# Block 1's transform to taps in two latitude halves of 64, for all four sequences at once

## The diff under test

Block 1's 128 latitudes are split in two parts of 64 (called quarters in the code, Q = 64). The 64 steps become 16 for latitudes 0 to 63, 16 for latitudes 64 to 127, and 32 for block 2 as before. A step of the first two kinds still reads 1 MB, now of 16 orders by 64 latitudes, and runs 32 sum matmuls of 64 columns in place of 16 of 128. From the load of z to the taps (z, dft, nx, xt, k, q, v) units 0 and 1 are now one part of 64 latitudes each for all 4 sequences, and the carry of the convolution runs from part to part; from the grams on, the units are pairs of sequences by 128 latitudes as before, and wait for the later part. Block 2 is done by units as before. The stores of z and its loads follow the parts, with pieces of 256 bytes in place of 512. The wait of the table loads for the first load of z is gone, outputs of block 1 are stored in two pieces per tile, and the list ORDER is new.

```diff
@@ -27,6 +27,8 @@
 HALO = TAPS - 1
 HP = P // 2
 LEVELS = 7
+Q = P // 2
+QUARTERS = P // Q
 
 A_UP, W_UP, H_UP = 64.0, 256.0, 16.0
...
 GROUPS = 4
 GROUP = P // GROUPS
 R = 2 * SEQS
-SLOTS = 2
-H_STEPS = NLAT // (GROUPS * SLOTS)
-L_STEPS = BLOCKS * H_STEPS
-L_PAIRS, H_PAIRS = L_STEPS // 2, H_STEPS // 2
+Q_STEPS, H_STEPS = NLAT // 16, NLAT // 8
+L_STEPS = QUARTERS * Q_STEPS + H_STEPS
+L_PAIRS, Q_PAIRS = L_STEPS // 2, Q_STEPS // 2
 LEGENDRE_BANKS = (4, 5)
 T_RING, S_RING = 3, 2
 X_CUTS = [0, 32, 96, 176, ORDERS]
...
@@ -57,19 +58,19 @@
 
 
 ORDER = """
-L m L L setup m L m L L L m L L m m m L m L L m m L L L m m m L L L L m L m m L L L L m L L m L a L L m m a m L a a L a L a a a
-z.0 a dft0.0 a dft1.0 nx.0 L m a L xt.0 a L k0.0 ba.0 L k1.0 L a z.1 sk.0 bb.0 q0.0 q1.0 a L decay.0 sq.0 L v0.0 L v1.0 L ss.0 L a
-sv.0 kk.0 L a vt.0 norm.0 gk.0 qk.0 L gate1.0 t0.0 gq.0 L ct1.0 L tct1.0 lb.0 a dft0.1 ct2.0 L a tct2.0 a dft1.1 ct3.0 L nx.1 L
-cr.0 gate0.0 tct3.0 xt.1 ct4.0 L k0.1 tct4.0 ba.1 L k1.1 ct5.0 bb.1 q0.1 tct5.0 L q1.1 sk.1 sq.1 L L v0.1 ct6.0 L decay.1 tct6.0
-cr.1 v1.1 w0.0 w1.0 L a oa.0 o.0 L ss.1 og.0 L qk.1 kk.1 ot.0 norm.1 gq.1 L lb.1 gk.1 m L sv.1 h0.0 L L t0.1 h1.0 ln.0 m L vt.1
-ct1.1 L ny.0 gate0.1 tct1.1 yt.0 ct2.1 z.2 m gate1.1 tct2.1 m dft0.2 dft1.2 ct3.1 tct3.1 F nx.2 ct4.1 tct4.1 xt.2 F ct5.1 ba.2
-k0.2 k1.2 sk.2 tct5.1 bb.2 q0.2 q1.2 ct6.1 decay.2 tct6.1 v0.2 F v1.2 w0.1 w1.1 m o.1 kk.2 sq.2 oa.1 qk.2 sv.2 og.1 ss.2 m d
-norm.2 z.3 gq.2 gk.2 gate0.2 F m lb.2 dft0.3 d ot.1 m vt.2 r.2 h0.1 d t0.2 m h1.1 ct1.2 F tct1.2 ln.1 dft1.3 gate1.2 ct2.2 F
-tct2.2 nx.3 F d ct3.2 xt.3 F tct3.2 d m ba.3 k0.3 bb.3 ct4.2 m k1.3 tct4.2 q0.3 q1.3 d decay.3 v0.3 ct5.2 sk.3 d tct5.2 F sq.3
-ny.1 ct6.2 v1.3 tct6.2 d m F w0.2 w1.2 m ss.3 sv.3 F o.2 oa.2 kk.3 lb.3 qk.3 norm.3 d gate1.3 gk.3 og.2 gq.3 ot.2 yt.1 gate0.3 F
-h0.2 d t0.3 F d F h1.2 ct1.3 F vt.3 tct1.3 d ct2.3 F ln.2 d tct2.3 F d ny.2 ct3.3 d F tct3.3 d F d F ct4.3 d F tct4.3 F yt.2 ct5.3
-d r.3 tct5.3 F d ct6.3 F d tct6.3 d w1.3 w0.3 F o.3 oa.3 og.3 F d d ot.3 F h0.3 F d F h1.3 d ln.3 F ny.3 d F d F d F yt.3 d d F F
-d d F d F d F d F F d d F F d F d d F d E d d
+setup L m m L a a L L m a a L a L L L L m L a m a L L L L L L a a m L L L m a z.0 a m L L dft0.0 m L m dft1.0 L L a L nx.0 xt.0 m
+m k0.0 L k1.0 L m m q0.0 q1.0 L L sk.0 v0.0 m m L sq.0 L L v1.0 m L m z.1 m m dft0.1 dft1.1 L L m nx.1 m L cr.0 xt.1 L k0.1 ba.0
+k1.1 L bb.0 L sk.1 q0.1 q1.1 a a L sq.1 ss.0 v0.1 L kk.0 a decay.0 a L v1.1 sv.1 L L norm.0 qk.0 gk.0 t0.0 gate1.0 L ct1.0 sv.0 L
+lb.0 L tct1.0 gq.0 a ct2.0 a a L tct2.0 ct3.0 L cr.1 ba.1 gate0.0 L tct3.0 bb.1 ct4.0 decay.1 vt.0 tct4.0 L ct5.0 L tct5.0 ct6.0 L
+tct6.0 w0.0 a w1.0 L ss.1 L o.0 oa.0 og.0 L m L kk.1 norm.1 L ot.0 m qk.1 L vt.1 gk.1 L gq.1 h0.0 lb.1 L t0.1 ct1.1 m h1.0 tct1.1
+L L ln.0 L ny.0 m z.2 yt.0 ct2.1 gate0.1 gate1.1 tct2.1 dft0.2 dft1.2 ct3.1 tct3.1 nx.2 F ct4.1 tct4.1 xt.2 F ct5.1 ba.2 k0.2
+tct5.1 k1.2 bb.2 q0.2 sk.2 ct6.1 q1.2 decay.2 tct6.1 v0.2 F v1.2 w0.1 w1.1 m sq.2 o.1 d oa.1 sv.2 kk.2 ss.2 m lb.2 qk.2 z.3 og.1
+norm.2 gk.2 gq.2 gate0.2 F m d dft0.3 ot.1 m vt.2 r.2 h0.1 d t0.2 m h1.1 ct1.2 ln.1 F tct1.2 dft1.3 gate1.2 ct2.2 F nx.3 tct2.2 F
+d xt.3 ct3.2 F tct3.2 ba.3 d bb.3 m k0.3 ct4.2 k1.3 tct4.2 q0.3 q1.3 ct5.2 d m decay.3 sk.3 d ny.1 tct5.2 F v0.3 ct6.2 m sq.3 v1.3
+tct6.2 d m F w1.2 sv.3 ss.3 F w0.2 oa.2 qk.3 d o.2 norm.3 lb.3 gq.3 og.2 kk.3 yt.1 gk.3 ot.2 gate0.3 F h0.2 d t0.3 F ct1.3 d vt.3
+F h1.2 ln.2 tct1.3 d F ct2.3 d F d F tct2.3 d ny.2 gate1.3 ct3.3 F tct3.3 d F F ct4.3 d F d tct4.3 F d ct5.3 yt.2 r.3 tct5.3 d
+ct6.3 F tct6.3 d F F w0.3 d w1.3 F o.3 d oa.3 d og.3 F ot.3 F d h0.3 F d F h1.3 d ln.3 F d F ny.3 d F yt.3 d d F F d d F d F d F d
+F F d d F d F d F F d d E d d
 """
 
 
...
-        for b in range(BLOCKS):
-            eng.dma_start(self.last[b][:, :, :], self.source_last[b]).then_inc(self.last_loaded, 16)
+        for i in range(QUARTERS + 1):
+            eng.dma_start(self.last[i][:, :, :], self.q_last[i] if i < QUARTERS else self.h_last).then_inc(self.last_loaded, 16)
 
     def load(self, eng, s):
...
+        eng.dma_start(self.table[s % T_RING][:, :], src).then_inc(self.t_loaded[s % T_RING], 16)
 
     def sum(self, pe, s):
-        half, step = divmod(s, H_STEPS)
-        table = self.table[s % T_RING][:, :].rearrange("p (m j k) -> p m j k", j=J, k=P)
-        last = self.last[half]
+        quarter = s < QUARTERS * Q_STEPS
+        wide, slots, step = (Q, 4, s % Q_STEPS) if quarter else (P, 2, s - QUARTERS * Q_STEPS)
+        table = self.table[s % T_RING][:, :].rearrange("p (m j k) -> p m j k", j=J, k=wide)
+        last = self.last[s // Q_STEPS if quarter else QUARTERS]
...
-            pe.wait_ge(self.last_loaded, 16 * BLOCKS)
+            pe.wait_ge(self.last_loaded, 16 * (QUARTERS + 1))
         flat = self.xs[:, :, :, :].rearrange("p j m r -> p j (m r)")
-        for slot in range(SLOTS):
+        for slot in range(slots):
             for j in range(J):
                 for g in range(GROUPS):
-                    i = g * SLOTS + slot
-                    m = step * GROUPS * SLOTS + i
-                    col = ((s % 2) * SLOTS + slot) * P
-                    out = self.banks[pair % 2][g * GROUP:(g + 1) * GROUP, col:col + P]
+                    if quarter:
+                        i = (g // 2) * 8 + (slot // 2) * 4 + (g % 2) * 2 + slot % 2
+                        m = step // 2 * 32 + i // 2 * 4 + step % 2 * 2 + i % 2
+                    else:
+                        i = g * 2 + slot
+                        m = step * 8 + i
+                    col = ((s % 2) * slots + slot) * wide
+                    out = self.banks[pair % 2][g * GROUP:(g + 1) * GROUP, col:col + wide]
                     if m == 0:
                         self.nc.tensor.matmul(out, self.xs_last[:, j, :], last[:, j, :], start=(j == 0),
...
+                dst = self.q_z[q, at:at + 8].rearrange("s r k -> r s k")
+                src = src.rearrange("r (s k) -> r s k", s=8)
+            else:
+                at = (pair - QUARTERS * Q_PAIRS) * 16 + g * 4
+                dst = self.h_z[at:at + 4].rearrange("s r k -> r s k")
+                src = src.rearrange("r (s k) -> r s k", s=4)
             eng.dma_start(dst, src).then_inc(self.stored[pair % S_RING], 16)
 
 
     def copier_stores(self, pair):
-        return pair % H_PAIRS >= H_PAIRS - 2
+        return pair % Q_PAIRS >= Q_PAIRS - 2 if pair < QUARTERS * Q_PAIRS else pair >= L_PAIRS - 2
 
     def wait_stored(self, eng, pairs):
         for i in range(S_RING):
             eng.wait_ge(self.stored[i], 16 * GROUPS * len(range(i, pairs, S_RING)))
 
...
-        return buf[:, :, TT * pair_of(u):TT * (pair_of(u) + 1), :]
+
+
+    def seqs_of(i):
+        return TT if block_of(i) else SEQS
+
+    def of_part(buf, i):
+        return buf[:, :, TT * pair_of(i):TT * (pair_of(i) + 1), :] if block_of(i) else buf[:, :, :, i * Q:(i + 1) * Q]
+
+    def xt_part(buf, i):
+        return of_part(buf[:, :, :].rearrange("p c (n x) -> p c n x", n=SEQS), i)
+
+    def bank_part(ap, i):
...
 
         pair = 0
         for s in range(L_STEPS):
-            if s == H_STEPS:
-                sp.wait_ge(z_loaded[0], 32)
             lg.load(sp, s)
             if s == T_RING - 1:
                 for dst, src in const_srcs:
@@ -511,8 +539,12 @@
             if stage == "out":
                 for j in range(TT):
                     job_emptied(sp, f"down{j}", r)
-                    sp.dma_start(out[TT * pair_of(r) + j, sl(block_of(r) * P, P), :], h_tile(r, j)).then_inc(stored, 16)
-        sp.wait_ge(stored, 16 * TT * UNITS)
+                    if block_of(r):
+                        sp.dma_start(out[TT * pair_of(r) + j, P:2 * P, :], h_tile(r, j)).then_inc(stored, 16)
+                    else:
+                        for n in range(TT):
+                            sp.dma_start(out[TT * pair_of(r) + n, sl(j * Q, Q), :], h_tile(r, j)[n * Q:(n + 1) * Q]).then_inc(stored, 16)
+        sp.wait_ge(stored, 16 * TT * (TT + 1) * PAIRS)
 
     def tensor_program(pe):
...
-        def transposes(kind, chunk, u):
+        def transposes(kind, chunk, u, place):
             for half in range(2):
                 job = f"{kind}{half}"
                 bank_free(pe, job, u)
                 for cc in range(2):
                     for n in range(TT):
-                        mm = nc.tensor.transpose(bank(job, u)[:, sl(cc * T + n * P, P)], chunk(n, 2 * half + cc), ident)
+                        mm = nc.tensor.transpose(place(bank(job, u)[:, sl(cc * T, T)], n), chunk(n, 2 * half + cc), ident)
                 mm.then_inc(full(job, u), 1)
+
+        in_turn = lambda ap, n: ap[:, sl(n * P, P)]
+        by_quarter = lambda ap, n: ap.rearrange("p (j n x) -> p n j x", j=TT, n=TT)[:, n]
 
         normed = lambda n, c: xn[:, n, sl(c * P, P)]
 
         def xt(u):
             after(pe, "xn", u)
-            transposes("xt", normed, u)
+            transposes("xt", normed, u, in_turn)
...
 
```

(102 more changed lines are left out.)

19 lines of the change are left out of this document (10 added, 9 removed).

## The computation

```python
coeff = complex(xi[..., 0], xi[..., 1]) * sqrt_eig          # xi: 32 x 256 (l) x 257 (m) x 2
x = einsum('nlm,mlk->nkm', coeff, pct)                      # pct: 257 (m) x 256 (l) x 256 (k = latitude)
h = irfft(x, n=512, axis=-1, norm='forward')[..., :]        # 32 x 256 latitudes x 512 channels
...
# layer 0, on h: sequence = the 256 latitudes, D = 512 channels
y = layernorm(h)
q, k, v = (silu(causal_dwconv(y @ w.T, conv_w)) for ...)    # 4 taps along the latitudes
beta = sigmoid(y @ b.T);  g = -exp(A_log) * softplus(y @ a.T + dt_bias)
# gated delta rule: for every latitude t
S = S * exp(g_t);  dv = (v_t - k_t S) * b_t;  S = S + k_t dv;  o_t = q_t S
h = h + (rmsnorm(o) * o_norm_w * silu(y @ g_proj.T)) @ o_proj.T
y = layernorm(h)
h = h + (silu(y @ wq_gate.T) * (y @ wq_up.T)) @ wq_down.T   # weights rounded to -s, 0, s by groups of 128
```

## Where the time went without the edit

| | before |
|---|---|
| time, median of 3 runs (lowest to highest) | 581.92 us (579.89 to 636.79) |
| the profiled execution's own time | 582.36 us |
| span of the slowest core in it | 580.6 us |
| busy TensorE matmul, weight load | 470.2 us, 355.7 us |
| busy VectorE, ScalarE, GpSimd | 334.6 us, 295.4 us, 232.8 us |
| sum matmuls (L234): busy, records | 96.8 us, 2048 |
| DMA, whole span | 91.78 MB in 23547 packets, 158 GB/s |
| chain that ended last: PE, DMA, VectorE | 51%, 23%, 11% |
| of it, loads of the tables | 20% |

### Profiler output for the unedited kernel

One profiled execution on the slowest core, in us unless ns is written; L12 is line 12 of the kernel. 1 busy time (PEld: TensorE's weight loads), 2 busy tenths in 40 slices (PEclk: granted clock), 3 DMA queues, 4 the chain that ended last, 5 costly groups with the idle time before them and its releaser, 6 DMA issues.

```text
span 580.6 us, 12484 instructions; the slowest of 8 cores (569.8 to 580.6 us)
## 1 busy us (share of the span) xinstructions
PE 470.2 (81%) x4788; PEld 355.7 (61%) x4788; DVE 334.6 (58%) x847; ACT 295.4 (51%) x821; POOL 232.8 (40%) x310
## 2 busy tenths in 40 slices
PE   0446565564169698999898999999999999999996
PEld 0334344443158586987577976688776777566662
DVE  0523632125165625475477988898836677478674
ACT  1034444234136533466456775376745666556673
POOL 2122441224120342005553077752255565366664
PEclk9999955556589989999899999999999999999999
DMA  8999999998599989878620002100000000100100
GB/s 249 321 319 319 330 337 327 330 332 286 154 321 305 344 287 321 293 233 310 232 78 1 2 19 73 38 1 1 2 2 1 36 2 1 38 2 0 38 2 37
DMA packets 23547, 91.78 MB, mean 158 GB/s; under 512 B 3840, under 2 KB 10368, under 8 KB 15168
## 3 DMA queue, kind: packets, MB, share of 16 engines
q1 hardware_dynamic: 16432, 74.73, 38.7%
q0 software_dynamic: 4240, 13.90, 7.4%
q10 hardware_dynamic: 2816, 2.36, 1.5%
HBM read 86.78 MB, written 4.19 MB: 157 GB/s over the span
## 4 chain that ended last, share of the span: by engine, by line
PE 51%; DMA 23%; DVE 11%; ACT 5%; issue 5%; POOL 4%; SPq 1%; ACTq 0%; DVEq 0%; POOLq 0%
DMA table<-in_table 20%; PE bank L526 11%; PE bank L720 10%; PE bank L234 9%; PE bank L734 6%; PE bank L627 2%; DMA z_tok<-z 2%; DVE ch_k L1144 2%; PE bank L549 2%; DVE acc_u L1240 1%; PE bank L559 1%; PE bank L672 1%; POOL acc_u L1338 1%; PE bank L660 1%; DVE ch_v L1144 1%
## 5 line engine op out<-in xcount | busy, mean ns | idle before, releaser
L234 PE MATMUL bank<-table,x_scaled 128*32 128x128 f32 x2048 | 96.8, 347 | 60.5 <-DMA table<-in_table 38.3
L234 PEld LDWEIGHTS bank<-table,x_scaled 128*32 128x32 f32 x2048 | 74.5, 138 | 77.0 <-issue 75.6
L1349 POOL DMA_DIRECT2D w_raw<-in_w_all x49 | 27.4, 560 | 153.0 <-DVE w_below L1027 101.0
L1338 POOL TENSOR_TENSOR acc_g<-acc_g 128x256 f32<-128x256 f32 x44 | 37.2, 845 | 62.8 <-DVE acc_g L1240 62.5
L720 PE MATMUL bank<-yt_hi,w_ternary 128*128 128x256 f16 x264 | 59.6, 273 | 0.9 <-DVE ch_v L1144 0.8
L720 PE MATMUL bank<-yt_lo,w_ternary 128*128 128x256 f16 x264 | 59.6, 272 | 0.0
L242 ACT ACTIVATE z_stage<-bank 128x512 f32<-128x512 f32 x32 | 19.1, 596 | 76.4 <-PE bank L234 76.4
L1240 DVE SCALAR_TENSOR_TENSOR acc_g<-bank,w_scale,acc_g 128x256 f32<-128x256 f32 x88 | 38.4, 478 | 32.1 <-ACT acc_g L943 32.1
L526 PE MATMUL bank<-xt_hi,wa_hi 128*128 128x256 f16 x192 | 52.4, 273 | 0.0
L526 PE MATMUL bank<-xt_hi,wa_lo 128*128 128x256 f16 x192 | 52.3, 273 | 0.0
L526 PE MATMUL bank<-xt_lo,wa_hi 128*128 128x256 f16 x192 | 52.3, 273 | 0.0
(11 more groups left out here) (210 smaller groups left out, 1157.1 us busy)
## 6 DMA issues: line engine op xcount, KB each, us to landing
table<-in_table SPq DMA_DIRECT2D x64, 1024.0 KB, 9.5
w_raw<-in_w_all POOLq DMA_DIRECT2D x53, 256.0 KB, 7.7
x_in<-in_x SPq DMA_DIRECT2D x1, 2056.0 KB, 12.4
out<-h SPq DMA_DIRECT2D x8, 256.0 KB, 2.1
z<-z_stage SPq DMA_DIRECT2D x112, 16.0 KB
z_tok<-z ACTq DMA_DIRECT2D x6, 256.0 KB, 3.8
dft_sb<-in_dft SPq DMA_DIRECT2D x1, 512.0 KB, 20.7
w_tok<-z ACTq DMA_DIRECT2D x2, 256.0 KB, 9.5
```

The source lines that it names most:

```text
L234: mm = self.nc.tensor.matmul(out, flat[:, j, m * R:m * R + GROUP], table[:, i, j, :], start=(j == 0 and m > 0), stop=(j == J - 1), tile_po ...
L1338: nc.gpsimd.tensor_tensor(first, first, second, ALU.add).then_inc(sems[f"{kind}_sum"], 1)
L1349: pool.dma_start(raw_of(kind, i), w_all[A_PIECES + i if kind == "m" else i]).then_inc(raw_loaded[n % RAW_RING], 16)
```

## Forecast, written ahead of the run

The prediction took the table stream to bound the kernel up to 145 us, TensorE from 160 to 292 us holding the stream back, then TensorE alone. It summed 582 - 18 + 6 = 570 us, said 571, range 556 to 590.

## On the chip

New time over old: 1.0334, so slower.

The changed kernel takes 598.59 us (median of 4 runs, 598.0 to 601.07) against 581.14 us. One of the four runs of the kernel before, 636.79 us, is in a slower state that every kernel here falls into now and then; without it their median is 580.36 us, and the ratios leave such runs out. The ratio is 1.0334 with a 95% interval of 1.0303 to 1.0365: slower by about 18 us. The forecast was 571 us.

What follows compares the result with a forecast made beforehand.

Steps and rivals of the forecast that it cites:

- From 160 to 292 us TensorE holds the stream back: Block 1's dft, transposes and taps: moving an estimated 24 us of TensorE work earlier restores 315 GB/s; sums end 18 us earlier.
- The gap of 15 us closes: Between 145 and 160 us, at 151 GB/s: table loads no longer wait for block 1's sums to go out and return.
- The early stretch has 75 us of idle time to take the work in: Up to 145 us TensorE is busy 70 us; slower narrow sums fit the idle 75 us, leaving little over with moved work.
- The narrow matmuls will need about 100 us in place of 61: First-stretch sums: weight loads take 0.81 of 1.08 us per 32 records, so halving columns was doubted to save time per record.
- The strongest way to a slower kernel, 590 us: Narrow matmuls take twice the time at half clock, TensorE limits the first stretch too, and it grows by 25 us.
- 4 to 8 us for the early stretch and small pieces: Cost set against the gain, for narrow sums plus moved work at a lower clock and smaller pieces in the stores.
- the gain of 18 us: From 145 to 292 us: 40.7 MB at 315 GB/s take 129 us instead of 147, so the sums end earlier.
- the cost of 6 us: The value used in the sum for the 4 to 8 us put on the first stretch and smaller store pieces.
- After the sums 289 us, unchanged: What follows the sums has the same work in nearly the same order, so its 289 us were taken as unchanged.

## Review

### Why the prediction was wrong

**The main cause.** The change puts work in the way of block 1's sums and gets almost nothing back for it. The sums of the first 128 latitudes now end at 165 us in place of 143 us. TensorE works through one list in turn, and the list now has the first part's wait for z, its transform and its taps in front of sum steps; with all of this put behind step 30, these sums ended at 155 us, so it makes 10 of the 22 us. From there to the last sum the changed kernel takes 140 us in place of 142 us, though TensorE has less to do in this stretch, for TensorE's load did not set the pace there. In the kernel before, the tables came at 318 GB/s from 160 to 240 us, as fast as in the first 145 us (315 GB/s), and with 132 of 144 tap matmuls of the second pair left out that kernel gained 3.8 us (ratio 0.9935). Besides, work on the state of unit 0 begins with a gram that needs both parts, and it starts at 215 us in place of 198 us. All sums end at 305 us in place of 285 us, and what follows takes 289 us in both kernels. The loss is not in the narrow steps: the kernel before with these alone is 3.4 us slower (ratio 1.0059), where the full change is 18 us slower (1.0334).

The steps of the prediction, one by one:

- *From 160 to 292 us TensorE holds the stream back, so moving 24 us of its work out brings the tables back to 315 GB/s and the sums end 18 us earlier.* This is the step that failed. It read two means over 132 us, TensorE busy for 118 us and 291 GB/s, as a limit that holds all the time. For 80 of these 132 us the stream already ran at its full 318 GB/s; only from 240 to 250 us, with TensorE busy throughout, did it fall to 167 GB/s, and after 280 us no table was left to ask for. With 14 us of this work left out, the kernel gained 4 us. The taps of one pair had filled the time in which the other pair's inverse went back and forth between TensorE, VectorE and ScalarE: with them left out, waits for its levels of 2.1, 1.2 and 1.1 us came up that the kernel before does not have. In the changed kernel TensorE is busy 79 us from step 40 to the last sum in place of 87 us, and these steps take 94 us in both. The clock went the wrong way too, 0.82 in place of 0.95 between 160 and 292 us (over the eight cores 0.82 to 0.87 and 0.95 to 0.98). It is not the cause of the 22 us, which are lost by step 28 (150 in place of 127 us); what it took from the gain behind step 32 was not separated.
- *The gap of 15 us closes.* It moved. With the table loads no longer held, the first load of z landed in 12.7 in place of 6.2 us, steps 20 to 22 took 17 us in place of 7, and the transform of part 1 stands in front of a step that ended 15 us after the one before it. When the transform of part 0 was put two steps later in the list, the time was the same (1.033): its wait is one link of a chain, and another link took its place. Before part 1's transform the trace shows waits for weight pieces, but with these moved away TensorE waited 7.6 us for the load of z there, and the step took as long.
- *The early stretch has 75 us of idle time to take the work in.* The idle time was there, but 21 us of it lay before the first step, in the wait for its table, and the rest in pieces of at most 6 us between steps, about half of it in waits for a table. With part 0's work taken out again, step 32 ended at 155 in place of 165 us, so this work alone delays the sums by 10 us. Of the rest, narrow steps are 3 us, and setup as the first word 3 us at step 32: with setup put back behind the fourth step it ended at 162 us, and the kernel took 596.2 us. If these add up, some 6 of the 22 us at step 32 are left; the order of the weight loads may hold them, but that was not tried.
- *The narrow matmuls will need about 100 us in place of 61, since weight loads bind.* Wrong: 61.9 us with 2048 records in place of 1024, with narrow steps alone put into the kernel before. The strongest way to a slower kernel, 590 us, rested on this, so it had the direction and a nearby time by a mechanism that the runs exclude.
- *4 to 8 us for the early stretch and small pieces.* The narrow steps cost 3.4 us, about that size, but the early stretch as a whole cost 22 us at step 32. In the terms of the sum, the gain of 18 us was 2 us (140 in place of 142 us from step 32 to the last sum), and the cost of 6 us was 22 us.
- *After the sums 289 us, unchanged.* Right: 288.9 us.

One thing was not in the prediction at all: the first gram needs all 128 latitudes of a pair, and a part brings 64 of four sequences. Half of the work for the second pair thus came onto the chain that leads to the first pair's gram. It took the early start of part 0 to make good for that: with part 0's work, from its load of z to its taps, put behind step 30, the first gram started at 242 us and the kernel took 623.2 us. The 25 us between this and the change are what the early start gives back to a division that costs more than that.

A rival was that preparations of feed-forward weights, pushed late by the early attention weights, crowd VectorE. With twelve of them taken out of steps 24 to 38 these steps took 5 us less; that is no main cause. Put between the levels of the inverse, the twelve cost 28 us.

### What to carry to other kernels

Cut a long stretch into shorter ones before you name its limit: a mean can hide that another limit holds for most of it. Before moving work away from a crowded stretch, leave it out there in one run: if that gains little, the stretch is bound by a chain or by the stream, and the work only filled their waits. Idle time in front of every step of a stream is no free room for work that has waits of its own, if an engine takes its list in turn. When work is divided anew, follow which divided piece the first dependent operation needs, for that sets what is on the chain.

### What the runs showed of the hardware

Matmuls with a quarter of the array's columns as weights, four side by side, were expected to be bound by their weight loads and are not. From the timeline of the changed kernel, one narrow step (weight loads, then matmuls), and from its chain, two narrow steps at the higher clock level:

```profile
104.37 1.73 PEld L243 LDWEIGHTS bank<-table,x_scaled 128*32 128x32 f32 x64 [2.79 <-issue]
104.40 1.94 PE L243 MATMUL bank<-table,x_scaled 128*32 128x64 f32 x64 [2.65 <-DMA table<-in_q_table]
```
```profile
125.54 1.92 PE bank L243 x128
```

A step of 64 records with 64 columns takes 1.94 us at the lower level (granted clock 0.50) and 0.96 us at the higher (1.00); one of 32 records with 128 columns took 1.97 us at the lower and, by the earlier trace rows, 1.08 us at the higher. The columns that pass count, not the number of matmuls, down to 64 columns with 32 columns of weights.

The issue of a store took longer in the changed kernel: a median of 462 ns with pieces of 256 bytes on the changed kernel's SyncE queue, where the kernel before had 312 ns. The block 2 stores of the changed kernel, with pieces of 512 bytes as before, took 426 ns, so most of the difference is not the piece. The Trainium skill, page "DMA: Bandwidth & Descriptors", section "Specifications", asks for transfers of 512 bytes or more for line rate. The kernel before with narrow steps alone bears this out only weakly: it raised the packets under 512 bytes from 3840 to 12240 and cost 3.4 us in all.
